# Moving work between the engines at the borders of a two-step attention kernel: a merged sum on TensorE, an adjacency product one step earlier, another order inside each attention group

## What was changed

It has five parts. (1) For the last two of four chunks of take_rows, TensorE sums the two gathered rows in PSUM with an identity matrix, after its 32 small matmuls for the row sums, and VectorE adds only the result. (2) The first adjacency block, rx_first(0), goes from the start of step n = 1 to step n = 0, behind flag_sum(0), into bank 4; VectorE takes it (take_w(0)) at the end of group 1 of step n = 0. (3) In step n = 1, TensorE turns only two of eight pieces before the logits of the next group's second tile, ScalarE runs the next exponential before the copies and not after them, and VectorE takes the row maximum after the first tile of the group and not after the second. (4) VectorE's additions of finished products stand before the read of the flags; the operation that reads the flags and the branch on it are no longer apart. (5) GpSimd runs the second norm of four tiles earlier in the last group.

```diff
@@ -274,7 +274,7 @@
         UT = sb("UT", [P, 2 * STEPS, D])
         lng = sb("lng", [P, D])
         negb = sb("negb", [P, P], BF16)
-        c_ld, c_ldg, c_wt, c_wt_out, c_id = (sem("c_" + v) for v in ("ld", "ldg", "wt", "wt_out", "id"))
+        c_ld, c_ldg, c_wt, c_wt_out, c_id, c_sum = (sem("c_" + v) for v in ("ld", "ldg", "wt", "wt_out", "id", "sum"))
 
         def load_y(eng, k):
             for j in range(NB):
@@ -629,9 +629,14 @@
                 def take_rows(c):
 
                     ts = slice(c * TPC, (c + 1) * TPC)
-                    dve.wait_ge(b_got[c], 32)
-                    ch.link(nc.vector.tensor_tensor(yg[:, 0, ts, :], yg[:, 0, ts, :], yg[:, 1, ts, :], ALU.add))
-                    ch.link(nc.vector.tensor_tensor(res[:, ts, :], res[:, ts, :], yg[:, 0, ts, :], ALU.add))
+                    if c < 2:
+                        dve.wait_ge(b_got[c], 32)
+                        ch.link(nc.vector.tensor_tensor(yg[:, 0, ts, :], yg[:, 0, ts, :], yg[:, 1, ts, :], ALU.add))
+                        ch.link(nc.vector.tensor_tensor(res[:, ts, :], res[:, ts, :], yg[:, 0, ts, :], ALU.add))
+                    else:
+                        dve.wait_ge(c_sum, c - 1)
+                        ch.link(nc.vector.tensor_tensor(res[:, ts, :], res[:, ts, :],
+                                                        bank[:, 4 + c, :].rearrange("p (t d) -> p t d", t=TPC), ALU.add))
                     tile_stats(ch, res, range(ts.start, ts.stop))
 
                 target(0)
@@ -997,6 +1002,14 @@
                     mm = nc.tensor.matmul(bank[:, 1, t:t + 1], kk[0:1, t * P:(t + 1) * P], ones[0:1, 0:1],
                                           start=True, stop=True)
                 mm.then_inc(rsum_done, 1)
+                pe.wait_ge(y_out, 2 * MB)
+                for c in range(2, NC):
+                    pe.wait_ge(b_got[c], 32)
+                    for k in range(2):
+                        mm = nc.tensor.matmul(bank[:, 4 + c, :], ident[:, :],
+                                              yg[:, k, c * TPC:(c + 1) * TPC, :].rearrange("p t d -> p (t d)"),
+                                              start=(k == 0), stop=(k == 1))
+                    mm.then_inc(c_sum, 1)
 
 
 
@@ -1081,7 +1094,7 @@
         LAST = (3, 7)
         UB = (7, 5, 6)
         WB = (4, 6)
-        WU = [7, 4, 7, 4, 7, 4, 4, 4]
+        WU = [4, 4, 7, 4, 7, 4, 4, 4]
         RXG = (4, 4, 5, 5, 6, 6, 7, 7)
         PV_FIRST = [k + 1 < RXG[k] + k % 2 for k in range(NG)]
 
@@ -1283,6 +1296,8 @@
                         continue
                     for s in range(G):
                         after_first(g, s)
+                        if g == NG - 1 and s == 0:
+                            second_norm(range(0, TPC))
                     for s in range(G):
                         after_second(g, s)
                     if g == NG - 3:
@@ -1295,7 +1310,6 @@
                         norm_of(slice(0, EARLY))
                         first_norm(range(TPC, EARLY))
                     if g == NG - 1:
-                        second_norm(range(0, TPC))
                         pool.wait_ge(d_stat, 4 * TPC)
                         norm_of(slice(TPC, EARLY))
                         second_norm(range(TPC, EARLY))
@@ -1504,7 +1518,7 @@
                             since(v)
                             for j in range(NSEG[n]):
                                 vc = op(nc.vector.max(cg[:, s, 8 * j:8 * j + 8], lowg[:, j * SEG:(j + 1) * SEG]))
-                            if s == (1 if g else 0) and g + 1 < NG:
+                            if s == 0 and g + 1 < NG:
                                 row_max(n, g + 1, 1)
                             if g == 0:
                                 if s == 0:
@@ -1595,46 +1609,34 @@
                     since(v)
                     nc.vector.scalar_tensor_tensor(out=fl[:, G:2 * G], in0=Z[:, b, :], scalar=TOP_P * (1 + SLACK),
                                                    in1=S(F_), op0=ALU.mult, op1=ALU.is_le).then_inc(flags_up, 1)
-                    def ask():
-                        dve.wait_ge(flags_sum, gg + 1)
-                        asked.append(op(nc.vector.tensor_reduce(any4i[0:1, gg:gg + 1], bank[0:1, 5, 0:2 * G], AX_X,
-                                                                ALU.max)))
-
-                    def answer():
-                        since(asked[-1])
-                        bad = dve.value_load(any4i[0:1, gg:gg + 1], min_val=0, max_val=P)
-                        with dve.If(bad > 0):
-                            if gg:
-                                dve.wait_ge(pv_done, G * gg)
-                            exact(b)
-                        dve.sem_inc(m_ready, 1)
-
-                    asked = []
-                    if n == 0:
-                        if g + 1 < NG:
-                            row_max(n, g + 1, 1)
-                        ask()
-                        answer()
-                    else:
-                        if g + 2 < NG:
-                            row_max(n, g + 2, 0)
-                        if g == 0:
-                            take_w(5)
-                        if g == 1:
-                            take_w(7)
-                        if g + 2 >= NG:
-                            add_pv(g - 1)
-                        ask()
-                        if 0 < g < NG - 2:
-                            add_pv(g - 1)
+                    if n == 0 and g + 1 < NG:
+                        row_max(n, g + 1, 1)
+                    if n and g + 2 < NG:
+                        row_max(n, g + 2, 0)
+                    if n and g == 0:
+                        take_w(5)
+                    if n and g == 1:
+                        take_w(7)
+                    if n and g:
+                        add_pv(g - 1)
                         for k in range(1, NG, 2):
                             if RXG[k] == g:
                                 add_rx(k)
-                        answer()
+                    dve.wait_ge(flags_sum, gg + 1)
+                    v = op(nc.vector.tensor_reduce(any4i[0:1, gg:gg + 1], bank[0:1, 5, 0:2 * G], AX_X, ALU.max))
+                    since(v)
+                    bad = dve.value_load(any4i[0:1, gg:gg + 1], min_val=0, max_val=P)
+                    with dve.If(bad > 0):
+                        if gg:
+                            dve.wait_ge(pv_done, G * gg)
+                        exact(b)
+                    dve.sem_inc(m_ready, 1)
                     v = op(nc.vector.scalar_tensor_tensor(out=S(EM), in0=Z[:, b, :], scalar=1e-12, in1=S(SM),
                                                           op0=ALU.mult, op1=ALU.max))
                     since(v)
                     nc.vector.reciprocal(fsc[:, b, :], S(EM)).then_inc(f_ready, 1)
+                    if n == 0 and g == 1:
+                        take_w(0)
 
                 row_max(0, 0, 0)
                 row_max(0, 0, 1)
@@ -1665,7 +1667,6 @@
 
                 dve.wait_ge(tq_done, NG * 4 * G)
                 dve.wait_ge(c_resb, NT)
-                take_w(0)
                 count(0, 0)
                 row_max(n, 0, 1)
                 for p in range(2):
@@ -1878,8 +1879,6 @@
                                              bank[:, WB[i], :], ACT.Copy).then_inc(sp_part, 1)
 
                 def take_pv(g):
-                    if g == 0:
-                        act.wait_ge(ab_fin, NC)
                     act.wait_ge(pv_done, G * (g + 1))
                     act.wait_ge(f_ready, g + 1)
                     for s in range(G):
@@ -1945,11 +1944,11 @@
                 nc.scalar.activation(xnT[:, 3 * CH:], hacc[:, 3 * TPC:, :].rearrange("p t d -> p (t d)"), ACT.Copy
                                      ).then_inc(u_act, 1)
                 for g in range(NG + 1):
+                    if g and g + 1 < NG:
+                        exp(1, g + 1, 0)
                     if g:
                         for k in range(4 * G):
                             copy_MT(1, g - 1, k)
-                    if g and g + 1 < NG:
-                        exp(1, g + 1, 0)
                     if g == NG - 1:
                         take_h(0)
                         take_h(1)
@@ -2001,6 +2000,7 @@
 
                     if n:
                         pe.wait_ge(xa_out, (c + 1) * TPC)
+                        pe.wait_ge(w_done, G)
                         if c:
                             pe.wait_ge(c_xT_a, 2 + c)
                     for i in range(TPC):
@@ -2045,7 +2045,6 @@
                     if u == 0:
                         pe.wait_ge(c_id, NT + 1)
                         pe.wait_ge(ab_fin, NC)
-                        pe.wait_ge(c_kk_a, 2 + 4)
                     elif u == 1:
                         pe.wait_ge(c_qq_v, 2 + 1)
                     elif u == 2:
@@ -2162,6 +2161,7 @@
                 make_ab(3)
                 logits(0, 1, 1)
                 flag_sum(0)
+                rx_first(0)
                 for g in range(1, NG):
```

(6 more changed lines are left out.)

## The program it belongs to

```python
# x: (2048, 128) f32, adj: (2048, 2048) of 0 and 1
x = x + L0_gnn(layernorm(x), adj)        # exp(cosine) attention masked by adj
x = x + L0_ffn(layernorm(x))             # 16 experts, top 2 of them per row
x = x + L1_gnn(layernorm(x), adj)        # below
x = x + L1_ffn(layernorm(x))             # top 2 of 8 experts, one choice for all rows

def L1_gnn(X, S):
    R = S + eye; R = R / R.sum(-1)
    Xf = Xa = X; Z = 0
    for n in range(2):
        A = top_p_attention(Xa)          # softmax(q @ k.T), the smallest set of entries of
                                         # each row that holds 0.9 of its mass, renormalised
        Xf = R @ Xf
        Xa = A @ Xa
        Z = Z + Xf @ U1[n].T + Xa @ U2[n].T
    return layernorm(X + Z) * g + b
```

## Baseline

| | us |
|---|---|
| median of 3 runs | 883.06 |
| profiled execution | 886.12 |
| its span | 884.4 |
| PE, DVE, ACT, POOL busy | 722.3, 664.9, 486.7, 277.2 |
| 352 to 486 (step n = 0): PE and DVE busy, of 134 | 123.81, 104.10 |
| 552 to 670 (step n = 1): PE and DVE busy, of 118 | 85.56, 107.90 |
| 670 to 800 (step n = 1): PE and DVE busy, of 130 | 109.91, 126.86 |
| last statistics of take_rows start, duration (L115) | 312.08, 0.87 |
| first exponential of step n = 1 (L1827) starts, duration | 495.22, 1.97 |

### Its profile

The page is one execution under the profiler, slowest core; times in us unless marked ns, Lnnn a source line. Parts: engine busy times, 40 slices in busy tenths (PEclk is TensorE's granted clock), DMA queues, the critical chain, the costliest instruction groups (busy, mean ns, idle before and its releaser), DMA issues.

```text
span 884.4 us, 15524 instructions
## 1 busy us (share of the span) xinstructions
PE 722.3 (82%) x5089; PEld 533.1 (60%) x5091; DVE 664.9 (75%) x2279; ACT 486.7 (55%) x723; POOL 277.2 (31%) x584
## 2 busy tenths in 40 slices
PE   4999999768999566799999898588677887986394
PEld 2455555427999542567778677476344766876253
DVE  6658686833444368889982679899998999999757
ACT  4777686404555225466463375467786686722153
POOL 3401421336666306300000034040432476770000
PEclk9999999888999769799999999697998998898788
DMA  8574000065888400000000000000000000301001
GB/s 156 94 115 71 31 13 13 26 161 160 240 235 232 144 0 1 1 1 1 1 1 2 1 1 2 1 1 1 1 1 1 1 2 1 97 1 32 0 1 48
DMA packets 47367, 41.94 MB, mean 47 GB/s; under 512 B 7376, under 2 KB 44112, under 8 KB 47280
## 3 DMA queue, kind: packets, MB, share of 16 engines
q1 hardware_dynamic: 29488, 19.95, 8.3%
q0 software_dynamic: 11456, 14.62, 8.0%
q10 hardware_dynamic: 6336, 6.32, 2.9%
HBM read 39.69 MB, written 9.57 MB: 56 GB/s over the span
## 4 chain that ended last, share of the span: by engine, by line
DVE 32%; PE 22%; ACT 5%; issue 4%; DVEq 1%; POOLq 0%; POOL 0%; ACTq 0%
DVE big L1587 5%; PE bank L2127 5%; PE bank L2110 5%; PE bank L2031 4%; DVE cand L1506 4%; DVE rm L1352 3%; DVE hacc L1501 3%; DVE cand L1358 2%; PE bank L2301 2%; DVE big L1576 2%; DVE cand L1526 2%; DVE big L1573 1%; DVE top L1521 1%; ACT big L1857 1%; PE bank L2038 1%
## 5 line engine op out<-in xcount | busy, mean ns | idle before, releaser
L1857 ACT ACTIVATE big<-bank 128x512 f32<-128x512 f32 x128 | 71.9, 598 | 77.0 <-PE bank L2110 76.2
L2110 PE MATMUL bank<-ident,big 128*128 128x128 f32 x512 | 83.9, 319 | 30.0 <-DVEq L1610 21.9
L2038 PEld LDWEIGHTS bank<-parts,adjT 128*128 128x128 bf16 x1536 | 89.8, 100 | 12.5 <-issue 7.7
L2031 PE MATMUL bank<-kk,qq 64*128 64x512 f32 x256 | 75.6, 716 | 26.4 <-ACT big L1827 26.4
L2110 PEld LDWEIGHTS bank<-ident,big 128*128 128x128 f32 x512 | 64.9, 161 | 51.7 <-DVEq L1610 22.9
L2038 PE MATMUL bank<-parts,adjT 128*128 128x128 bf16 x1536 | 91.9, 223 | 4.2 <-DVE xnT L1447 3.4
L1587 DVE SCALAR_TENSOR_TENSOR big<-big,st 128x2048 f32<-128x2048 f32 x32 | 75.2, 2388 | 5.0 <-PE bank L2110 5.0
L1827 ACT ACTIVATE big<-bank,negm 128x2048 f32<-128x2048 f32 x32 | 62.8, 1961 | 23.9 <-DVE negm L1362 23.9
L399 POOL DMA_INDIRECT ys_scratch<-big,parts x62 | 60.0, 967 | 31.6 <-ACT big L754 21.9
L844 PE MATMUL bank<-big,xn 128*128 128x512 f32 x128 | 62.2, 608 | 5.4 <-DVE big L546 5.4
L828 PE MATMUL bank<-xnT 128*128 128x512 f32 x128 | 62.7, 615 | 2.3 <-DVE xnT L535 2.3
(11 more groups left out here) (377 smaller groups left out, 1520.0 us busy)
## 6 DMA issues: line engine op xcount, KB each, us to landing
big<-in_L_ffn_w_dram SPq DMA_DIRECT2D x93, 128.0 KB
big<-in_adj_dram POOLq DMA_DIRECT2D x8, 512.0 KB, 7.6
big<-xs_scratch ACTq DMA_DIRECT2D x31, 132.0 KB
kk<-in_adj_dram POOLq DMA_DIRECT2D x4, 512.0 KB, 8.1
qq<-in_adj_dram POOLq DMA_DIRECT2D x4, 512.0 KB, 10.0
xs_scratch<-hacc SPq DMA_DIRECT2D x9, 132.0 KB
xs_scratch<-hacc ACTq DMA_DIRECT2D x8, 132.0 KB
res<-in_x_dram SPq DMA_DIRECT2D x4, 256.0 KB, 6.0
```

Source lines behind the costliest of these rows:

```text
L1857: nc.scalar.activation(MT[:, 4 * q:4 * q + 4, s * P:(s + 1) * P], bank[:, 5 + q % 2, :].rearrange("p (j i) -> p j i", j=4), ACT.Copy).then ...
L2031: nc.tensor.matmul(bank[:, c, :], qq[lo:lo + DA, (g * G + s) * P:(g * G + s + 1) * P], kk[lo:lo + DA, c * CH:(c + 1) * CH], start=True, st ...
L2038: mm = nc.tensor.matmul(bank[:, b, i * P:(i + 1) * P], adjT[:, jt, t * P:(t + 1) * P], parts[:, k, jt, :], start=(jt == 0 and k == 0), sto ...
L2110: mm = nc.tensor.transpose(bank[:, 5 + q % 2, j * P:(j + 1) * P], mk[:, s, jt * P:(jt + 1) * P], ident[:, :])
```

## A guess before measuring

The prediction saw no single bound where the change acts and priced each part in its own stage: +4 + 2.5 - 3.3 + 0, some 3.5 us slower, giving 886.5 us, range 881.5 to 891.

## Timing with the edit

Slower: a run takes 1.2% more time than it did.

The changed kernel takes 893.76 us, the median of 4 runs (891.25 to 896.46), beside 884.59 us for the kernel before on the same chip (881.52 to 886.91). That is about 9 us slower, above the forecast range. The ratio, which is not formed from the two medians alone (they divide to 1.0104), is 1.0117, with a 95% interval of 1.0078 to 1.0158. The profiled execution took 895.53 us, its span 893.8 us. The first lines of its profile page show hardly any more work on VectorE, busy for 665.6 us (664.9 before); TensorE is busy for 728.8 us (722.3).

A forecast was written before the change was run, and what follows sets the result against it.

The forecast's parts named there:

- The groups of the second step: Groups of step n = 1, VectorE bound: 3.2 us of logits waits vanish, about 3 us bare after flags' read; net about 0.
- The merged sum: take_rows: TensorE's late sums at the low clock cost 5 to 6 us, about 2 return in warm transposes; net +4.
- At the start of the second step the block goes away: Start of step n = 1: 5.52 us block leaves, VectorE's count can begin at 497.3 instead of 500.64; net -3.3 us.
- In the first step the block costs 2.5: Step n = 0: moved block takes 5.5 us or more, ends about 362 to 363, work behind runs faster; net +2.5 us.
- The rival in the prediction: TensorE stays at low clock after sums and through moved block, nothing comes back: 891 us; chance of slower 0.42.

## Afterwards

### Why the prediction was wrong

Forecast were 886.5 us and a range up to 891, no clear change; measured were 893.76 us beside 884.59, 1.17% slower (0.78 to 1.58%).

The main cause is two of the five parts together, of similar weight: VectorE's additions moved from the gap between the flags' read and the branch to the place ahead of the read, and the sum of the gathered rows moved to TensorE. With the additions put back, the changed kernel falls from 1.0117 to 1.006 of the kernel before; with the gathered rows summed by VectorE again as well, to 1.0011, no difference that can be measured. Put alone into the kernel before, these parts cost 0.58% and 0.52%; the moved adjacency block alone cost 0.01%, the new order inside the groups 0.21%, with zero inside its interval. GpSimd's earlier norm was not measured alone; it is part of the kernel at 1.0011. The share of each cause is less sure than their sum, as the intervals at 1.0117 (1.0078 to 1.0158) and at 1.006 (1.0032 to 1.0088) overlap.

1. "The groups of the second step: net about 0." This is the step that failed. It was built from 3.2 us of vanishing waits for logits against about 3 us for the flags' read; in the two traces the groups went from 250.19 to 254.31 us. The vanishing waits were 2.0 us. The read was mis-sized: the idle time between it and the next operation grew from 4.2 to 8.9 us over the groups, as 0.98 to 1.30 us now stand bare each time, 0.5 to 1.0 us more in each of seven groups, where I had 0.3 to 0.7. The last four groups of that step show it apart from all else: 138.55 to 139.40 us in all eight traces with the additions between read and branch, 141.71 in the changed kernel, and 142.97 with only the additions moved. The Trainium skill, in "Advanced Engine Details and Errata", Control Flow Timing, has about 108 ns for a compare-and-branch; no row here separates the branch, but the whole of result, register load, branch and next operation took 0.98 us or more, so by that figure the branch in itself would be, as an estimate, a small share of it.

   A term that the prediction left out came on top: the wait for the flags' sum grew from 2.7 to 5.1 us. Its cause is open. TensorE's go-ahead to transpose (m_ready) hangs on the same branch, but with only the additions moved this wait was 1.0 us, and it was 0 with only the adjacency block moved, so it varies for reasons that have nothing to do with the read.

2. "The merged sum: +4, as 5 to 6 us are lost and 2 come back." Gross it was near: the stretch from the first gathered row to the statistics went from 12.63 to 18.67 us, 6.0 more (12.62 to 12.64 us in all five traces in which VectorE does all the adding), VectorE waiting 5.9 and 1.4 us for TensorE. (The prediction's own figures, sums until 317 to 318 and 1.6 us behind them, against 312.95, give 5.7 to 6.7 and not 5 to 6.) What came back behind it was mis-sized, 0.9 us and not 2, so about +5.2 in the trace; and even the 0.9 may be chance, as this stretch took from 39.0 to 41.9 us in traces of kernels that are the same up to its end. TensorE did not enter the transposes behind the sums warm: the granted clock over them was 0.55, and they took 3.47 us beside 3.65. The price has two parts. In one run with the sums queued behind 32 small matmuls the stretch was 4.1 us longer than before; with the small matmuls moved ahead it was 2.6 us longer, the sums then starting as the rows landed; with TensorE kept busy until then as well, it was 0.3 us shorter. The granted clock was 0.54 in the changed kernel's sums, between the levels of 1.2 and 2.4 GHz and near the lower; 32 small matmuls and 8.67 us of idle time stood ahead of them. It was 1.00 with TensorE kept busy, and the same eight pieces took 6.76 us at 0.54 and 3.67 us at 1.00. The Trainium skill, in "TensorE: Matmul & The Clock Gate", What's actually happening, has this gate: half rate after idleness, and released by activity. The trace agrees with the first half; as to the second, TensorE was busy with the 32 small matmuls for 6.98 us, and the clock was 0.50 in them and still 0.54 over the sums.

3. "At the start of the second step the block goes away: -3.3." The first link was right: VectorE's first pass over the exponentials of this step (the count) came 3.2 us earlier against what stood ahead of it. But the stretch as a whole shrank by 1.9 us only, because VectorE then waited 1.18 us for the next tile's logits. TensorE idled 2.79 us in the place left empty, the granted clock over those logits was 0.56, and they took 3.57 us where they took 1.99 right behind the block before. At 1.99 us they would have ended at 506.0, ahead of VectorE at 506.5 (an estimate from these rows). The removed work had kept TensorE, and with it the clock, going for its neighbours.

4. "In the first step the block costs 2.5." Right: the stretch up to the end of its group 7 grew by 2.2 us, the block starting when GpSimd was done and the logits behind it running at the high clock (1.00). Alone, the moved block left the kernel's time as it was (883.46 beside 883.95 us).

5. The rival in the prediction, a low clock through both the sums and the moved block with 891 us, named the right side. The low clock was there in the sums, and over the transposes behind them. It did not last through the block (0.76 in it, 1.00 behind), and the rival too held the flags' read at zero net.

The prediction's terms add up to 3.2 us and not to the 3.5 it names, which changes nothing. In the traces the same four terms are, in their order, about +5.2, +2.2, -1.9 and +4.1.

Open stays why the version with TensorE kept busy, whose stretch at the sums is as short as before, was still 0.41% (0.17 to 0.66%) slower in its timed runs. So the low clock is shown as the cause of the longer stretch, not as a part of the kernel's time that comes back with the clock. Open is also how much more than the 3.8 us seen in the last four groups the moved additions cost, alone, in time (about 5 us from 4 runs, interval 3.4 to 6.8).

### What to carry to other kernels

Time between a flag's read and a branch on it is a place to put work that is ready: moving that work to the front is no neutral tidying. An engine that is free on average may be busy or slow just where the helping work lands: look up what stands ahead of it in that engine's queue, when its data land, and at which clock that stretch runs. Work taken from TensorE at a place where it then idles can be worth less than its own duration, as the clock of what follows may go with it: here 1.9 us came back for a block of 5.5.

### What the runs showed of the hardware that was not expected

- A gap of 2.79 us on TensorE, in a stretch with a granted clock of 0.98 (499 to 504 us), was followed by 0.56 over the next 3.7 us. In the three other traces with the block moved the same gap was followed by logits of 3.36 to 3.51 us:

```profile
499.00:504.00 5.00, 2.21 (x6) 0.68 (x4) 4.25 (x5) 2.06 (x2) 0.00 (x0) 0.98 0.00 0
504.00:507.70 3.70, 3.69 (x9) 1.37 (x10) 2.40 (x3) 2.10 (x2) 0.76 (x4) 0.56 0.00 0
```

- 32 one-element matmuls took 3.73 us right behind other work, at a granted clock of 1.00, and 6.98 us after some 8 us of idle time, at 0.50, though each moves only one column.
- Stretches in which nothing was changed differ between executions, and only some do. Groups 1 to 3 of the second step took 110.99 us in the trace of before, 107.80 us with only the merged sum and the small matmuls changed, and 106.54 us with only the block moved; groups 4 to 7 took 139.20, 139.03 and 139.07. A difference of 4 us in the first three groups therefore shows nothing by one trace, and one of 1 us in the last four does, which is why the shares above are taken from timed runs and from the last four groups. The profiled execution of before (886.12 us) was itself slower than the median of its timed runs.
